# Six chained 3x3 convolutions: a shared product for convolution 0 in 20 of its 32 steps

### Which function is being tuned?

```python
def conv(x, w, b):            # x: (8, 16, 512, 512) f32, w: (16, 16, 3, 3)
    return lax.conv_general_dilated(x, w, (1, 1), ((1, 1), (1, 1)),
        dimension_numbers=('NCHW', 'OIHW', 'NCHW')) + b[None, :, None, None]

for w1, b1, w2, b2 in layers:                 # three layers, six convolutions
    x = conv(relu(conv(x, w1, b1)), w2, b2) + x

# the position term: one more layer, added to the result
rel = tril(q - k)                             # 512 x 512
pos = maximum(rel.max(-1), |L_multiplier * init_L|)[:, None]
nd = log(|c * rel| + 1) / (log(|c * pos| + 1) + 1e-6)
bias = relu(nd[..., None] * W1[0] + b1) @ W2 + b2      # 32 hidden values, 16 channels
return x + bias.transpose(2, 0, 1)[None]
```

### What was edited?

Convolution 0 works with the shared product in steps 11 to 30. Its x tiles of these steps come in with even and odd columns apart. VectorE makes the pair sums of near; the pair sums of far are not computed, but put together from the near sums of two following steps by four DMA transfers. The rows of the position term are made tile by tile in two turns instead of four at once. The weights of convolutions 4 and 5 and the table are loaded later, the preparation of the table moves to later steps, step 27 of convolution 4 becomes plain, and the number of buffers and who hands on which step change. (PREPARE holds the step at convolution 2 and the step at convolution 3 at which the table is prepared.)

```diff
-SHARED = (2, 4)
+SHARED = (0, 2, 4)
-SHARED_AT = {(2, 6): 3, (4, 0): 0}
-PLAIN = ((2, 0), (2, 1), (2, 30), (4, 1), (4, 29), (4, 30), (4, 31))
-ROWS_LEAD = {0: 5, 30: 5, 29: 7}
+SHARED_AT = {(2, 6): 3, (4, 0): 0, (4, 23): 1}
+PLAIN_FIRST = 11
+PLAIN_LAST = 31
+PLAIN = ((0, 2), (0, 30), (2, 0), (2, 1), (2, 30), (4, 1), (4, 27), (4, 29), (4, 30), (4, 31))
+ROWS_SPREAD = (0, 0, 1, 1)
+ROWS_LEAD = {0: 5, 30: 5, 29: 7, 28: 11}
...
-HANDS = {'ACT': ((0, 0), (0, 2), (0, 3), (0, 4), (1, 0), (1, 1), (1, 2), (1, 3), (1, 4), (1, 28), (2, 0), (2, 1), (2, 2), (2, 7), (3, 0), (3, 25), (3, 28), (3, 30), (4, 1), (4, 23), (4, 24), (4, 28), (4, 30)), 'DVE': ((0, 5), (0, 11), (1, 9), (1, 10), (1, 30), (3, 7), (3, 27), (4, 31))}
-PREPARE = (1, 0)
+HANDS = {'ACT': ((0, 0), (0, 3), (0, 4), (1, 0), (1, 2), (1, 3), (1, 4), (1, 11), (1, 28), (2, 0), (2, 1), (2, 2), (3, 0), (3, 28), (3, 30), (4, 1), (4, 23), (4, 28), (4, 30)), 'DVE': ((0, 1), (0, 2), (0, 5), (1, 1), (1, 7), (1, 30), (3, 27), (4, 24), (4, 29), (4, 31))}
+WEIGHTS_AT = {(1, 0): 3, (1, 3): 4, (1, 5): 5}
+LARGE_AT = (1, 4)
+PREPARE = (3, 2)
...
-NEAR = (4, 3, 3, 4, 4, 3)
-FAR = (5, 3, 4, 4, 5, 2)
+NEAR = (4, 3, 3, 3, 3, 2)
+FAR = (5, 3, 4, 3, 5, 2)
-PAIR_SUMS = 2
-NEAR_SUMS = {2: 2, 4: 3}
+PAIR_SUMS = {0: 2, 2: 2, 4: 2}
+NEAR_SUMS = {0: 2, 2: 2, 4: 2}
+SUMMED_AT = {(1, 1): 0, (1, 0): 2, (3, 0): 4}
+SUMS_LATER = (0, 1)
...
+X_SUMS_AT = {min(TURN[0, k - 2] + SUMS_LATER[0], TURN[0, k - 1] - 1): k for k in range(PLAIN_FIRST, PLAIN_LAST + 1)}
+X_FAR_SUMS_AT = {min(TURN[0, k - 1] + SUMS_LATER[1], TURN[0, k] - 1): k for k in range(PLAIN_FIRST, PLAIN_LAST)}
...
 def shares(c, k):
+    if c == 0:
+        return PLAIN_FIRST <= k < PLAIN_LAST
     return c in SHARED and (c, k) not in PLAIN
+
+def planar(L, k):
+    return shares(0, k) if L == 0 else L in SHARED
...
+            def far_sums_of_x(k):
+
+                i = k % PAIR_SUMS[0]
+                sp.wait_ge(near_sums_made[0], k - PLAIN_FIRST + 2)
+                if k - PLAIN_FIRST >= PAIR_SUMS[0]:
+                    sp.wait_ge(conv_done[0], k - PAIR_SUMS[0] + 1)
+                for q in range(4):
+                    m = k + (q % 2 == TURNED[0])
+                    sp.dma_start(far_sums[0][quad(q), i, :, :],
+                                 near_sums[0][quad(q), m % NEAR_SUMS[0], :, :]).then_inc(x_far_sums_in[i], 16)
...
-                if c == 1 and k < 1:
-                    load_weights(3)
-                elif c == 1 and k == 1:
+                if j in X_FAR_SUMS_AT:
+                    far_sums_of_x(X_FAR_SUMS_AT[j])
+                if (c, k) in WEIGHTS_AT:
+                    load_weights(WEIGHTS_AT[c, k])
+                if (c, k) == LARGE_AT:
                     sp.dma_start(large_sb[:, :], large).then_inc(large_in, 16)
-                elif c == 1 and 2 <= k < 4:
-                    load_weights(k + 2)
...
-            def hidden_rows(k):
+            def hidden_rows(k, f):
...
+            def x_sums(k):
+
+                wait_x_near(dve, k)
+                if k - PLAIN_FIRST >= NEAR_SUMS[0]:
+                    dve.wait_ge(conv_done[0], k - NEAR_SUMS[0] + 1)
+                sum_pairs(near_sums[0][:, k % NEAR_SUMS[0], :, :], by_parity(0, k, near(0, k))).then_inc(near_sums_made[0], 1)
```

More of the change, by code:

```diff
@@ L87, in rows_turn @@
     return max(TURN[5, m - (2 if m > LATE else 1)], TURN[5, m] - ROWS_LEAD.get(m, 6))
+X_SUMS_AT = {min(TURN[0, k - 2] + SUMS_LATER[0], TURN[0, k - 1] - 1): k for k in range(PLAIN_FIRST, PLAIN_LAST + 1)}
+X_FAR_SUMS_AT = {min(TURN[0, k - 1] + SUMS_LATER[1], TURN[0, k] - 1): k for k in range(PLAIN_FIRST, PLAIN_LAST)}
 ROWS_AT = {}
 for m in range(STEPS):
-    ROWS_AT.setdefault(rows_turn(m), []).append(m)
+    for f in range(TILES):
+        ROWS_AT.setdefault(min(rows_turn(m) + ROWS_SPREAD[f], TURN[5, m] - 1), []).append((m, f))
 def shares(c, k):
+    if c == 0:
+        return PLAIN_FIRST <= k < PLAIN_LAST
     return c in SHARED and (c, k) not in PLAIN
+def planar(L, k):
+    return shares(0, k) if L == 0 else L in SHARED
 SHARED_TURNS = {job: n for n, job in enumerate(job for job in JOBS if shares(*job))}
@@ L155, in conv_kernel @@
         near_sums = {L: sb(f"near_sums{L}", [P, NEAR_SUMS[L], 2, PLANE]) for L in SHARED}
-        far_sums = {L: sb(f"far_sums{L}", [P, PAIR_SUMS, 2, PLANE]) for L in SHARED}
+        far_sums = {L: sb(f"far_sums{L}", [P, PAIR_SUMS[L], 2, PLANE]) for L in SHARED}
         shared_sb = sb("shared_sb", [P, 2, 2, PLANE])
@@ L182, in conv_kernel @@
         near_sums_made = {c: sem(f"near_sums_made{c}") for c in SHARED}
-        far_sums_made = {c: sem(f"far_sums_made{c}") for c in SHARED}
+        far_sums_made = {c: sem(f"far_sums_made{c}") for c in SHARED if c > 0}
+        x_far_sums_in = [sem(f"x_far_sums_in{i}") for i in range(PAIR_SUMS[0])]
         shared_done, shared_read = sem("shared_done"), sem("shared_read")
@@ L248, in conv_kernel, with by_parity, sums_by_parity, sums_of @@
         shared = ps[:, 2 * SUMS:2 * SUMS + 2, 0:PLANE]
-        def by_parity(L, slot):
-            if L in SHARED:
+        def by_parity(L, k, slot):
+            if planar(L, k):
                 return slot.rearrange("p s (o n) -> p s o n", o=2)[:, :, :, 0:PLANE]
             return slot[:, :, 1:COLS + 1].rearrange("p s (n o) -> p s o n", o=2)
-        def sums_by_parity(j, c):
-            if c in SHARED:
+        def sums_by_parity(j, c, k):
+            if planar(c, k):
                 return sums(j).rearrange("p s (o n) -> p s o n", o=2)
             return sums(j).rearrange("p s (n o) -> p s o n", o=2)
[L261 to L266, removed]
+        def sums_of(j, c, k):
+            return sums_by_parity(j, c, k) if planar(c, k) else sums(j)
+        def columns_of(c, k, slot):
+            return by_parity(c + 1, k, slot) if planar(c, k) else slot[:, :, 1:COLS + 1]
         def last_part(part):
@@ L341, in _ @@
             sp.wait_ge(padded, 1)
-            for c, k in JOBS:
+            for j, (c, k) in enumerate(JOBS):
                 L = c + 1
@@ L376, in position @@
             def position(k, to, at, count):
-                pe.wait_ge(hidden_made, k + 1)
+                pe.wait_ge(hidden_made, TILES * (k + 1))
                 for f in range(TILES):
@@ L407, in columns @@
             def columns(c, k, begin, end):
-                if c not in SHARED:
+                if not planar(c, k):
                     return [(i, i + begin, begin, end - begin, i == 0, i == 2) for i in range(3)]
@@ L422, in conv @@
                     pe.wait_ge(weights_in[c], 16)
-                    if c in SHARED:
-                        pe.wait_ge(weights_made[c], 1)
                 wait_banks(j, c, k)
@@ L427, in conv @@
                     position(k, to, begin, end - begin)
+                if shares(c, k) and shared_upto(c, k) == 1:
+                    pe.wait_ge(weights_made[c], 1)
                 for n, step in enumerate(columns(c, k, begin, end)):
@@ L434, in conv @@
                                 pe.wait_ge(shared_read, SHARED_TURNS[c, k])
-                            pe.wait_ge(far_sums_made[c] if t else near_sums_made[c], shared_upto(c, k))
-                            src = far_sums[c][:, k % PAIR_SUMS, :, :] if t else near_sums[c][:, k % NEAR_SUMS[c], :, :]
+                            if t == 0:
+                                pe.wait_ge(near_sums_made[c], shared_upto(c, k))
+                            elif c == 0:
+                                pe.wait_ge(x_far_sums_in[k % PAIR_SUMS[0]], 64 * ((k - PLAIN_FIRST) // PAIR_SUMS[0] + 1))
+                            else:
+                                pe.wait_ge(far_sums_made[c], shared_upto(c, k))
+                            src = far_sums[c][:, k % PAIR_SUMS[c], :, :] if t else near_sums[c][:, k % NEAR_SUMS[c], :, :]
                             i, first, at, count, start, stop = 1, 0, 0, PLANE, True, True
@@ L467, in _, with pair_sums @@
         def _(pool):
-            def pair_sums(L, src, to):
-                both = by_parity(L, src)
+            def pair_sums(L, k, src, to):
+                both = by_parity(L, k, src)
                 return nc.gpsimd.tensor_tensor(to, both[:, :, 0, :], both[:, :, 1, :], ALU.add)
@@ L488, in complete_sums @@
                 pool.wait_ge(*next_done(L, k))
-                if k >= PAIR_SUMS:
-                    pool.wait_ge(conv_done[L], k - PAIR_SUMS + 1)
-                pair_sums(L, far(L, k), far_sums[L][:, k % PAIR_SUMS, :, :]).then_inc(far_sums_made[L], 1)
+                if k >= PAIR_SUMS[L]:
+                    pool.wait_ge(conv_done[L], k - PAIR_SUMS[L] + 1)
+                pair_sums(L, k, far(L, k), far_sums[L][:, k % PAIR_SUMS[L], :, :]).then_inc(far_sums_made[L], 1)
             def first_far(k):
@@ L513, in _ @@
                     quads_before = next_done(L, k - 1)
-                if k > 0 and shares(L, k - 1):
+                if 1 < L < CONVS and k > 0 and shares(L, k - 1):
                     complete_sums(L, k - 1, quads_before)
```

(55 more changed lines are left out.)

### What did one profiled run look like?

How to read it: one execution, slowest core, us unless ns; L and a number is a source line. 1 busy time by engine, 2 the same in 40 slices (tenths; PEclk the granted TensorE clock), 3 DMA queues, 4 the chain that set the end, 5 groups by cost and what they waited for, 6 DMA issues and landing times.

```text
span 522.2 us, 26570 instructions; the slowest of 8 cores (517.9 to 522.2 us)
## 1 busy us (share of the span) xinstructions
PE 512.2 (98%) x12032; PEld 386.2 (74%) x12032; DVE 333.1 (64%) x368; ACT 369.8 (71%) x435; POOL 373.8 (72%) x357
## 2 busy tenths in 40 slices
PE   8979999999999999999999999999999999999996
PEld 2435655777888888888888888888888888887573
DVE  4244765677686667776667676667676568884424
ACT  2855777766766767666767766776766788767993
POOL 2333598797678888888889888889888686685521
PEclk9998999999999999999999999999999999999999
DMA  8993432332123332223333322333121121121124
GB/s 199 254 279 114 146 103 84 123 115 91 53 118 125 123 123 84 99 73 119 125 124 93 107 66 110 125 124 122 46 83 45 43 64 43 45 63 64 45 103 143
DMA packets 16240, 55.01 MB, mean 105 GB/s; under 512 B 2336, under 2 KB 3104, under 8 KB 16128
## 3 DMA queue, kind: packets, MB, share of 16 engines
q1 hardware_dynamic: 15840, 52.85, 31.0%
q10 hardware_dynamic: 288, 0.46, 0.3%
HBM read 35.15 MB, written 18.16 MB: 102 GB/s over the span
## 4 chain that ended last, share of the span: by engine, by line
PE 89%; ACT 5%; DMA 2%; issue 2%; DVE 1%; POOL 0%; SPq 0%; DVEq 0%; ACTq 0%; POOLq 0%
PE ps L447 85%; PE ps L380 4%; DMA near<-x 1%; ACT near L544 1%; ACT hidden L544 1%; ACT far L575 1%; ACT near L568 1%; DMA far<-kept 1%; ACT far L618 1%; DVE near L700 1%; DVE near L669 0%; ACT near L563 0%; POOL far L481 0%; ACT shared_sb L555 0%; POOL far L497 0%
## 5 line engine op out<-in xcount | busy, mean ns | idle before, releaser
L447 PE MATMUL ps<-near,w 64*32 64x512 f32 (+1 forms) x5256 | 479.7, 501 | 3.7 <-issue 3.7
L447 PE MATMUL ps<-far,w 64*32 64x512 f32 (+1 forms) x5256 | 473.5, 502 | 0.9 <-POOL far L497 0.3
L481 POOL COPY far<-near 32x1028 f32<-32x1028 f32 x283 | 307.1, 1086 | 114.4 <-ACT near L563 61.8
L447 PEld LDWEIGHTS ps<-near,w 64*32 64x32 f32 x5256 | 268.0, 107 | 65.2 <-issue 21.3
L447 PEld LDWEIGHTS ps<-far,w 64*32 64x32 f32 x5256 | 253.3, 106 | 52.8 <-issue 14.6
L700 DVE SCALAR_TENSOR_TENSOR near<-ps,small_sb,far 128x512 f32<-128x512 f32 x128 | 92.6, 773 | 60.2 <-PE ps L447 59.2
L563 ACT ACTIVATE near<-near 128x1024 f32<-128x1024 f32 x57 | 60.4, 1060 | 85.8 <-DVE near L669 85.8
L669 DVE TENSOR_TENSOR near<-ps,shared_sb 128x1024 f32<-128x1024 f32 x57 | 74.7, 1311 | 47.4 <-ACT shared_sb L555 31.8
L700 DVE SCALAR_TENSOR_TENSOR far<-ps,final_bias,far 128x512 f32<-128x512 f32 (+1 forms) x66 | 45.4, 731 | 54.0 <-PE ps L447 53.9
L723 DVE TENSOR_REDUCE near_sums<-near 128x512 f32<-128x1024 f32 x57 | 71.3, 1251 | 6.2 <-DVE near L700 5.5
L471 POOL TENSOR_TENSOR far_sums<-far 128x512 f32<-128x512 f32 x57 | 62.6, 1098 | 13.4 <-ACT far L583 3.6
(11 more groups left out here) (34 smaller groups left out, 106.2 us busy)
## 6 DMA issues: line engine op xcount, KB each, us to landing
out<-far SPq DMA_DIRECT2D x31, 514.0 KB, 3.8
near<-x SPq DMA_DIRECT2D x29, 514.0 KB, 4.6
far<-x SPq DMA_DIRECT2D x29, 514.0 KB, 3.8
near<-x SPq DMA_DIRECT2D x12, 128.5 KB, 5.8
far<-kept SPq DMA_DIRECT2D x10, 128.5 KB, 2.7
w<-weights SPq DMA_DIRECT2D x5, 192.0 KB, 8.0
kept<-near SPq DMA_DIRECT2D x14, 64.2 KB, 5.3
large_sb<-large SPq DMA_DIRECT2D x1, 527.0 KB, 9.2
```

What stands on the lines that cost most here:

```text
L447: mm = pe.matmul(tile, w_sb[c][half(h), i, t, cut, :], src[half(h), f // 2, first:first + count], start=start and L < CONVS, stop=stop)
L481: nc.gpsimd.tensor_copy(out=far(L, k)[q, :, :], in_=near(L, k + 1)[q, :, :]).then_inc(quads_in(L, k), 16)
```

### How fast was the old version?

| what | value |
|---|---|
| time, median of 3 runs | 528.38 us |
| the profiled execution | 523.97 us, span 522.2 us on its slowest core (517.9 to 522.2) |
| TensorE busy | 512.2 us, 98% |
| VectorE busy | 333.1 us, 64% |
| ScalarE busy | 369.8 us, 71% |
| GpSimd busy | 373.8 us, 72% |
| chain that ended last | TensorE 89%, ScalarE 5%, DMA 2% |

### Faster or slower?

The kernel now needs 1.1% less time.

The changed kernel takes 519.7 us (median of 4 runs, 517.97 to 523.03) against 528.06 us of the kernel before. The ratio of the two is 0.9887, with a 95% interval from 0.9848 to 0.9926: 1.1% faster, or 6.0 us (3.9 to 8.0); the medians lie 8.4 us apart. Run again on another chip the ratio was 0.9865 (0.9819 to 0.9912).

A forecast was written before the change was run, and what follows sets the result against it. TensorE was taken to set the pace, gapless in the steady part. Shorter steps -7.4, start -3.5 and new waits +0.5 gave -10.4 us, so 528.4 becomes 518.0 us, 8 times in 10 between 512.0 and 523.0.

The forecast's parts named there:

- 19 steps x 0.39 = 7.4 us: TensorE's steady part: 20 more shared steps in convolution 0, one fewer in convolution 4, each 0.39 us shorter than plain.
- the largest term: The shorter shared steps on TensorE in the steady part, 7.4 us off the path that sets the end.
- The start: From 32 to 40 us: table and two sets of weights leave the crowded DMA stretch, counted as 3.5 us gained.
- the 7.2 us that the forecast counted at the start: TensorE's idle time, 3.8 us, and the lower granted clock, about 3.4 us; only 3.5 us was counted as gain.
- 0.5 us allowed: Allowance for small new waits, with VectorE tight at about 13.2 us of every 14.9 us round in the steady stretch.
- missed by much: Steady stretch: bank pairs have two further steps, over 4.5 us, to come free; no place found where they come much late.
- The way to a slower kernel: VectorE frees banks late, 0.8 us in each of 16 rounds, plus a longer start: 531 us; slower given 0.03.

### Why was the prediction right in the outcome, and which of its terms were off?

**The main cause.** The 20 steps of convolution 0 with a shared product are shorter on TensorE, which has next to no gap in the steady stretch. Such a step took 2.16 us and a plain one 2.57 us in the changed kernel, and a round of six steps went from 15.49 to 15.06 us. With only the sharing of convolution 0 taken back out, the kernel took 526.76 us, where the changed kernel took 520.06 and the kernel before 526.39 us on the same chip. The sharing carries 6.7 to 7.5 us, one new wait of 1.1 us already paid; the forecast had 19 steps x 0.39 = 7.4 us.

**The outcome.** The forecast was 518.0 us, 10.4 us less than before. Measured were 519.7 us and a ratio of 0.9887, which is 6.0 us less (3.9 to 8.0); the medians differ by 8.4 us. The direction and the range held, and the largest term held with its mechanism; the gain was put too high.

**The start: the term that was mis-sized.** The forecast gave 3.5 us to the table and two sets of weights leaving the crowded stretch from 32 to 40 us. They were worth 1.0 to 1.3 us, not clear of the noise: with them loaded as early as before, the changed kernel took 521.03 instead of 520.06 us. The gap of TensorE in the middle of a step stayed, with 2.4 us of idle time in the mean of the cores against 3.1 us before, because the x tiles, which stayed, keep the DMA engines busy: their share from 24 to 40 us was 0.83 after the change and 0.91 before. Where seven loads of x were halved (which leaves out part of the input), the share fell to 0.54, the idle time to 0.55 us, and the granted clock stayed at 1.00 on all cores. The change moved 0.9 MB away, and this run took out 1.8 MB more. Even so the time fell by only about 2.7 us, with overlapping intervals: the 7.2 us that the forecast counted at the start (3.8 of idle time, 3.4 of the clock) were read on the one core that had it worst. What exactly stops TensorE stays open. In the gap of the kernel before, core 6, the trace shows one packet on the queue of instructions and the queue of data 97.4% busy. The Trainium skill, page "Runtime: NRT & Kernel Launch", section "Instruction fetch mechanics", says that each engine fetches its instructions in blocks of 16 KiB over a DMA queue of its own, mostly hidden. The size agrees: the 100 packets of this queue in the changed kernel carry 1.64 MB, 16.4 KB each. If the gap is such a fetch behind the data, it was not hidden here, with up to 3.7 us; no run shows the fetch apart from the traffic.

**The new waits: 0.5 us allowed, about 2.4 us measured.** One stands near 140 us, where two shared steps follow each other and the second needs the bank of shared products that ScalarE has not yet read: 0.9 to 1.3 us on each core. It is gone with the sharing of convolution 0 taken out. The other stands near the end, 0.9 to 1.9 us, where ScalarE makes the second half of the rows of a step behind the reading of two banks. It is there without the sharing too (1.0 to 1.7 us by core) and gone with the rows made at once, so it comes from the rows in pieces. The forecast looked for trouble on VectorE, and found no bank "missed by much"; both waits hang on what ScalarE does first.

**The sum with the terms as measured:** -7.8 for the steps (19 x 0.41), -1.3 for the loads, +1.1 and +1.3 for the two waits is -6.7 us, and the ratio says -6.0 (3.9 to 8.0).

**The way to a slower kernel.** The forecast named VectorE, nearly full, as what could free banks late in every round, for 531 us. VectorE went to 82% in the steady stretch, and no wait of TensorE there names it. ScalarE, only 75% busy, was the one that could make it slower: with the four tiles of rows of the position term made in one turn, as before the change, and all else changed, a round took about 16.0 us instead of 15.1, and the kernel 539.38 us, 2.25% over the kernel before. The mechanism is the one that the forecast named, a bank that comes free late in every round, on another engine. The forecast gave the rows in pieces no term. They show no gain without the sharing (that kernel, 526.76 us, has them and takes the time of the kernel before), but with four rows in one turn the sharing loses about 12 us against that kernel in place of gaining 7.

### What carries over to other kernels?

Where TensorE has no gaps, count its columns: the time of fewer columns is what is gained, and it is read from two neighbouring steps of one timeline. Then look at the engine that hands back the bank of which there is only one (here the pair of banks for shared products, read by ScalarE), and at what stands ahead of that read in its order, whatever its share of busy time: 2.27 us of rows ahead of a read of 0.67 us, in place of 0.97 us, cost about 1 us in every round. To shorten a gap that transfers cause, compare the bytes moved away with all bytes of the stretch before giving the change credit for it.

### What did the runs show of the hardware?

TensorE can stop in the middle of a step, with no wait in its program, while transfers fill the DMA engines: 2.2 to 3.7 us at a stretch on every core of the kernel before, with a DMA share of 0.91 in the mean from 24 to 40 us, and under 1.0 us of idle time in all there on every core with the share at 0.54. After such a stop the granted clock was lower on some cores and 1.00 on others (core 7 of the kernel before had stopped for 3.3 us and kept 1.00); the lowest means of a window of 8 us were 0.77 and 0.71 of full speed, between the levels of 1.2 and 2.4 GHz. It fell on none where the gap had gone. How long it stops differs from core to core of one execution, 1.1 to 3.8 us of idle time from 24 to 40 us in the changed kernel, and the core with the least has the shortest span (509.3 us, where the longest is 521.1 us); the gap alone is too short to explain the whole spread.
